# A vision tower of one layer with experts: every slot of the schedule placed anew, last chunk joined by tiles

**Trace summary.** The page is one execution under the profiler, slowest core; times in us unless marked ns, Lnnn a source line. Parts: engine busy times, 40 slices in busy tenths (PEclk is TensorE's granted clock), DMA queues, the critical chain, the costliest instruction groups (busy, mean ns, idle before and its releaser), DMA issues.

```text
span 318.2 us, 8822 instructions
## 1 busy us (share of the span) xinstructions
PE 233.6 (73%) x3343; PEld 159.5 (50%) x3343; DVE 162.3 (51%) x580; ACT 141.8 (45%) x231; POOL 181.0 (57%) x217
## 2 busy tenths in 40 slices
PE   5959878795888938786888978768888999971000
PEld 1423535463263623443645867657777777761000
DVE  6603468755956738838287555573224243444201
ACT  1543768272271730645647737445444444540000
POOL 6302626930255873477827471557777777777760
PEclk9997999997897997999969799969999999995555
DMA  6597030363064761051213242264555537433110
GB/s 68 101 186 89 8 31 14 26 272 29 36 254 56 318 182 26 9 158 37 54 49 121 57 122 55 47 179 126 140 146 144 157 97 186 109 85 81 29 41 16
DMA packets 80109, 31.34 MB, mean 98 GB/s; under 512 B 57989, under 2 KB 76998, under 8 KB 79558
## 3 DMA queue, kind: packets, MB, share of 16 engines
q1 hardware_dynamic: 75252, 17.07, 27.6%
q0 software_dynamic: 4096, 6.30, 6.8%
q10 hardware_dynamic: 722, 7.42, 5.8%
HBM read 13.47 MB, written 16.25 MB: 93 GB/s over the span
## 4 chain that ended last, share of the span: by engine, by line
PE 35%; DVE 24%; issue 11%; ACT 9%; POOL 8%; SPq 6%; DMA 4%; POOLq 0%; DVEq 0%; ACTq 0%
POOL taken L530 5%; PE b_h L759 5%; SPq L377 5%; PE b_h L760 4%; DVE probs L1022 4%; DVE smax L1018 3%; PE b_s L779 3%; PE b_y L768 3%; DMA k_diag<-kT 3%; PE b_m L668 3%; PE b_p L656 3%; PE b_t L737 2%; ACT silu L919 2%; DVE stats L995 2%; PE b_h L639 2%
## 5 line engine op out<-in xcount | busy, mean ns | idle before, releaser
L520 POOL DMA_INDIRECT pages_x<-xn_parts,slots x64 | 63.4, 991 | 24.2 <-issue 18.1
L530 POOL DMA_INDIRECT taken<-pages_y,slots x64 | 61.6, 962 | 22.5 <-issue 21.3
L493 POOL TENSOR_TENSOR rstd<-var,neg_half 128x4 f32<-128x4 f32 x16 | 16.4, 1026 | 77.2 <-DVE var L1003 77.0
L1174 DVE TENSOR_TENSOR hidden<-silu,b_h 128x512 f32<-128x512 f32 x28 | 19.2, 686 | 48.2 <-ACT silu L919 48.1
L759 PE MATMUL b_h<-w_hi,pageT 128*128 x112 | 33.9, 329 | 5.7 <-ACT pageT L913 4.5
L760 PE MATMUL b_h<-w_lo,pageT 128*128 x112 | 30.8, 298 | 0.0
L919 ACT ACTIVATE silu<-b_h 128x512 f32<-128x512 f32 x28 | 16.7, 598 | 25.4 <-PE b_h L760 25.4
L759 PEld LDWEIGHTS b_h<-w_hi,pageT 128*128 128x128 f32 x112 | 22.4, 200 | 11.3 <-issue 10.8
L913 ACT CAST pageT<-b_t 128x512 fp32r<-128x512 f32 x28 | 16.5, 588 | 22.9 <-PE b_t L737 22.9
L858 ACT ACTIVATE probs<-probs 128x992 f32<-128x992 f32 x16 | 16.5, 1032 | 19.8 <-DVE probs L1022 19.8
L760 PEld LDWEIGHTS b_h<-w_lo,pageT 128*128 128x128 f32 x112 | 22.6, 202 | 0.2
(11 more groups left out here) (144 smaller groups left out, 474.3 us busy)
## 6 DMA issues: line engine op xcount, KB each, us to landing
page_in<-pages_x SPq DMA_DIRECT2D x28, 256.0 KB, 3.0
pages_x<-w ACTq DMA_DIRECT2D x3, 2048.0 KB, 6.6
pages_y<-page_out SPq DMA_DIRECT2D x28, 128.0 KB
w<-in_L_ffn_w_dram SPq DMA_DIRECT2D x4, 512.0 KB, 8.9
patches<-in_x_dram SPq DMA_DIRECT2D x32, 32.0 KB, 2.7
pages_x<-xn_parts,slots POOLq DMA_INDIRECT x64, 2.5
pages_x<-w ACTq DMA_DIRECT2D x1, 1024.0 KB
taken<-pages_y,slots POOLq DMA_INDIRECT x64
```

The costliest lines, as they stand in the source:

```text
L520: pool.indirect_dma_start(out=pages_x[group_of(c)], out_offset=bass.IndirectOffsetOnAxis(ap=slots[:, batch_of(c), at:at + 1], axis=0), in_ ...
L530: pool.indirect_dma_start(out=taken[:, c % 3, t, k], out_offset=None, in_=pages_y[group_of(c)][0:QUAD * PAGE * quads_of(c)], in_offset=bas ...
L1174: nc.vector.tensor_tensor(hidden[:, n % 2], silu[:, n % 2], h[:, :, 1], ALU.mult).then_inc(hid_done, 1)
```

**Starting point.**

- median of 3 runs: 319.93 us (317.94 to 320.89)
- profiled execution, its own time: 319.97 us
- span of that execution: 318.2 us
- TensorE matmul busy: 233.6 us (73%)
- VectorE busy: 162.3 us (51%)
- ScalarE busy: 141.8 us (45%)
- GpSimd busy: 181.0 us (57%)
- share of the chain that ended last: PE / DVE / issue / ACT / POOL: 35% / 24% / 11% / 9% / 8%
- PE busy from 180 to 240 us, from 240 to 290 us: 49.72 of 60 us, 42.58 of 50 us
- mean granted TensorE clock, 120 to 180 us, 180 to 240 us: 0.89, 0.94 of full

**Reference program.**

```python
h = patches(x) @ W.T + b + pos_embed                      # 4 images, 1024 tokens each, 64 features
# attention over 31 neighbours at distance 2, 8 heads of 8; tokens of even and of odd place never meet
qkv = layernorm(h) @ w_qkv + b_qkv
attn = softmax(einsum('blhd,blkhd->blhk', q, k[:, nbr]) * 8 ** -0.5)
h = h + einsum('blhk,blkhd->blhd', attn, v[:, nbr]).reshape(b, l, 64) @ w_proj + b_proj
# experts: 16, hidden width 128, the best 2 of each token, their two weights scaled to a sum of 1
probs = softmax(layernorm(h) @ gate_w + gate_b)
top_probs, top_idx = top_k(probs, 2)
y_e = (silu(x @ w1[e]) * (x @ w2[e])) @ w3[e]
h = h + sum over the token's 2 experts of weight * y_e
```

**Change tried.** All slot tables have new numbers. The quads of the first group begin at slot 18 of step 7 (before: slot 56 of step 8). The waits at the end of the slot search are moved to its next call and to the page count. The last chunk is gathered on a semaphore for each tile, and joined and stored tile by tile; the other chunks are joined as before.

```diff
@@ -19,37 +19,36 @@
 PAGE, QUAD = 128, 4
 
 PE_AT = (
-    dict(score=(2, 8, 11, 20), turn_attn=9, project=16, turn_xn1=17, turn_probs=(30, 34, 39, 41), qk=30,
-         apply_probs=(31, 43, 45, 54), v=35, turn_x2=52, logits=60, patches=53, embed=63, rank=62,
-         turn_page_ids=10),
-    dict(score=(0, 5, 13, 20), turn_attn=5, project=27, turn_xn1=34, turn_probs=(24, 31, 44, 48), qk=25,
-         apply_probs=(44, 46, 48, 53), v=18, turn_x2=47, logits=53, patches=51, embed=55, rank=60,
-         turn_page_ids=25))
+    dict(score=(0, 3, 8, 9), turn_attn=5, project=16, turn_xn1=8, turn_probs=(20, 27, 41, 44), qk=16,
+         apply_probs=(37, 43, 59, 61), v=20, turn_x2=46, logits=57, patches=41, embed=52, rank=62, turn_page_ids=7),
+    dict(score=(1, 5, 6, 9), turn_attn=1, project=20, turn_xn1=29, turn_probs=(14, 21, 28, 38), qk=57,
+         apply_probs=(25, 38, 39, 50), v=32, turn_x2=40, logits=45, patches=34, embed=53, rank=61,
+         turn_page_ids=12))
 ACT_AT = (
-    dict(attn=6, exp=(8, 30), xn1=17, probs=(23, 40, 43, 56), qk=26, exp_top=4, v=(53, 54), x2=58, patches=63),
-    dict(attn=18, exp=(18, 29), xn1=33, probs=(46, 48, 49, 58), qk=46, exp_top=10, v=(18, 22), x2=54, patches=32))
+    dict(attn=13, exp=(16, 20), xn1=15, probs=(23, 35, 41, 48), qk=19, exp_top=1, v=(27, 29), x2=55, patches=44),
+    dict(attn=23, exp=(11, 24), xn1=38, probs=(20, 24, 29, 41), qk=15, exp_top=9, v=(40, 58), x2=45, patches=32))
 DVE_AT = (
-    dict(centre=(7, 25, 29, 38), count_pages=4, page_ids=17, add_attention=31, stats2=34, weigh_top=34, split_x2=43,
-         divide=51, pick_top=53, place_top=53, tokens=58, stats1=61, route=53),
-    dict(centre=(8, 9, 14, 16), count_pages=11, page_ids=23, add_attention=28, stats2=31, weigh_top=48, split_x2=45,
-         divide=57, pick_top=58, place_top=60, tokens=4, stats1=18, route=62))
+    dict(centre=(5, 10, 15, 17), count_pages=1, page_ids=10, add_attention=19, stats2=24, weigh_top=42, split_x2=27,
+         divide=54, pick_top=52, place_top=52, tokens=44, stats1=62, route=63),
+    dict(centre=(2, 8, 11, 12), count_pages=10, page_ids=12, add_attention=29, stats2=31, weigh_top=43, split_x2=43,
+         divide=53, pick_top=48, place_top=53, tokens=40, stats1=46, route=63))
 POOL_AT = (
-    dict(normalise2=4, normalise1=52),
-    dict(normalise2=37, normalise1=53))
+    dict(normalise2=7, normalise1=57),
+    dict(normalise2=56, normalise1=23))
 SP_AT = (
-    dict(patches=58, keys=58),
-    dict(patches=13, keys=36))
-ZERO_AT = ((4, 13), (6, 13), (5, 13))
-QUAD_AT = dict(turn=0, copy=5, up=6, silu=14, gate=14, flip=24, take=29, down=33, hand=35, store=58)
+    dict(patches=1, keys=42),
+    dict(patches=58, keys=20))
+ZERO_AT = ((5, 8), (6, 8), (8, 8))
+QUAD_AT = dict(turn=3, copy=8, up=11, silu=19, gate=22, flip=29, take=36, down=43, hand=44, store=64)
 
 
 GROUPS = ((0, 1), (2, 3, 4, 5), (6, 7))
 TAIL_QUAD = 16
 BATCHES = ((0, 1), (2, 3), (4, 5), (6,), (7,))
-QUADS_FROM = ((8, 56, 14), (11, 8, 19), (14, 44, 18))
-SCATTERS_FROM = ((5, 24, 6), (7, 26, 4), (8, 55, 7), (10, 40, 19), (12, 35, 16))
-GATHERS_FROM = ((12, 4, 12), (14, 62, 6), (18, 33, 4))
-COMBINE_AFTER = 18
+QUADS_FROM = ((7, 18, 21), (10, 23, 16), (16, 50, 18))
+SCATTERS_FROM = ((5, 41, 4), (7, 50, 4), (9, 23, 4), (10, 22, 15), (12, 59, 31))
+GATHERS_FROM = ((10, 62, 7), (16, 63, 6), (20, 9, 2))
+COMBINE_AFTER = 2
 EARLY = 6
 LAST_STEP = 20
 PAGES_STEP = 9
@@ -59,8 +58,8 @@
     0: dict(turn_tok=8, turn_patches=4, embed=3),
     1: dict(turn_xn1=18, qk=2, v=4, turn_patches=4, embed=2),
     2: dict(score=6)}
-HI_AT = ((2, 6), (3, 2))
-LOW_AT = ((2, 23), (3, 20))
+HI_AT = ((2, 21), (4, 1))
+LOW_AT = ((3, 32), (4, 27))
 EPS = 1e-5
 MASKED = -1e30
 
@@ -294,6 +293,7 @@
         gathered = [sem(f"gathered{n}") for n in range(3)]
         weighted, taken_added, result_made = sem("weighted"), sem("taken_added"), sem("result_made")
         stored = [sem("stored0"), sem("stored1")]
+        last_taken = [sem(f"last_taken{t}") for t in range(TILES)]
         LNS = 3
         ROUTE = 13
 
@@ -395,9 +395,14 @@
                     y_stored[n % YB], 16)
 
             def store(c):
-                sp.wait_ge(result_made, c + 1)
-                sp.dma_start(out[c // 2].rearrange("(t p g) e -> g p t e", t=TILES, g=2)[c % 2],
-                             result[:, c % 2]).then_inc(stored[c % 2], 16)
+                rows = out[c // 2].rearrange("(t p g) e -> g p t e", t=TILES, g=2)[c % 2]
+                if c < CHUNKS - 1:
+                    sp.wait_ge(result_made, c + 1)
+                    sp.dma_start(rows, result[:, c % 2]).then_inc(stored[c % 2], 16)
+                else:
+                    for t in range(TILES):
+                        sp.wait_ge(result_made, c + 1 + t)
+                        sp.dma_start(rows[:, t], result[:, c % 2, t]).then_inc(stored[c % 2], 16)
 
             sp.wait_ge(c_rows, 3)
             loads = 0
...
@@ -530,7 +535,7 @@
                 pool.indirect_dma_start(
                     out=taken[:, c % 3, t, k], out_offset=None, in_=pages_y[group_of(c)][0:QUAD * PAGE * quads_of(c)],
                     in_offset=bass.IndirectOffsetOnAxis(ap=slots[:, batch_of(c), at:at + 1], axis=0),
-                ).then_inc(gathered[c % 3], 16)
+                ).then_inc(last_taken[t] if c == CHUNKS - 1 else gathered[c % 3], 16)
 
             for i in range(LAST_STEP + 2):
                 embed, qkv, attend, finish, route = roles(i)
@@ -1103,6 +1108,7 @@
                                         ALU.mult).then_inc(weighed, 1)
 
             def find_slots(b):
+                wait(dve, ends_kept, b)
                 tiles = TILES * len(BATCHES[b])
                 n = len([m for m in range(b) if group_of(BATCHES[m][0]) == group_of(BATCHES[b][0])])
                 u, a = (room[:, 0], fill_at[:, 0]) if n == 0 else (room[:, 1], fill_at[:, 1])
...
@@ -1149,10 +1155,10 @@
                 nc.vector.scalar_tensor_tensor(room[:, 1], fresh[:, 1:], float(PAGE), over[:], ALU.mult,
                                                ALU.subtract)
                 nc.vector.tensor_tensor(fill_at[:, 1], moved[:], total, ALU.add).then_inc(ends_kept, 1)
-                dve.wait_ge(ends_kept, b + 1)
 
             def count_pages(group):
                 n, runs = pages_of(group), batches_in(GROUPS[group])
+                dve.wait_ge(ends_kept, batch_of(GROUPS[group][-1]) + 1)
                 nc.vector.tensor_scalar(ended[0:n, 0:runs], page_line[0:n, 0:runs, 1:], iota_p[0:n, 0:1], None,
                                         ALU.is_le).then_inc(ends_counted, 1)
                 dve.wait_ge(ends_counted, group + 1)
@@ -1179,7 +1185,27 @@
                 nc.vector.tensor_copy(page_out[:, n % YB].rearrange("p j e -> p (j e)"),
                                       y_bank(n)[:, 0:QUAD * E]).then_inc(y_copied, 1)
 
+            def combine_last(c):
+                dve.wait_ge(weighed, batch_of(c) + 1)
+                wait(dve, taken_added, c)
+                wait(dve, result_made, c)
+                wait(dve, stored[c % 2], 16 * (c // 2))
+                for t in range(TILES):
+                    at = place_of(c)[0] + t
+                    dve.wait_ge(last_taken[t], 32)
+                    nc.vector.tensor_tensor(taken_w[:, t], taken[:, c % 3, t],
+                                            top_w[:, batch_of(c), at].unsqueeze(2).to_broadcast([128, 2, E]),
+                                            ALU.mult).then_inc(weighted, 1)
+                    dve.wait_ge(weighted, c + 1 + t)
+                    nc.vector.tensor_tensor(taken_sum[:, t], taken_w[:, t, 0], taken_w[:, t, 1],
+                                            ALU.add).then_inc(taken_added, 1)
+                    dve.wait_ge(taken_added, c + 1 + t)
+                    nc.vector.tensor_tensor(result[:, c % 2, t], taken_sum[:, t], resid[:, c, t],
+                                            ALU.add).then_inc(result_made, 1)
+
             def combine(c):
+                if c == CHUNKS - 1:
+                    return combine_last(c)
                 dve.wait_ge(weighed, batch_of(c) + 1)
                 dve.wait_ge(gathered[c % 3], 16 * 2 * TILES * (c // 3 + 1))
                 wait(dve, taken_added, c)
```

More of the change, by code:

```diff
@@ L419, in _ @@
                         store(c)
-            for g in range(2):
-                sp.wait_ge(stored[g], 16 * CHUNKS // 2)
+            sp.wait_ge(stored[0], 16 * CHUNKS // 2)
+            sp.wait_ge(stored[1], 16 * (CHUNKS // 2 - 1 + TILES))
         @block.gpsimd
```

**Outcome.** Change in run time: +3.2%.

The changed kernel takes 328.79 us (median of 4 runs, 326.62 to 329.45) where the kernel before, timed beside it, takes 320.41 us: a ratio of 1.0317, 95% interval 1.0272 to 1.0362. It is slower by 3%. The profiled execution has a span of 327.6 us. Ratios and intervals here are taken over the executions in the faster of the two states that this program runs in, so a ratio need not be the quotient of the medians beside it.

A forecast was written before the change was run, and what follows sets the result against it. The prediction took GpSimd, issuing one indirect DMA after another every 1.25 us from 203.89 us on, to bound the kernel. Its terms 3.8 + 3.05 + 1 + 4 = 11.9 us, off 319.9, gave 308 us, range 299 to 318.

The forecast's parts named there:

- the fourth term: Last chunk's second layer norm: comes earlier through earlier queries and keys and spread page groups; 4 us, called the weakest term.
- Keys off the chain: First steps: queries and keys made at slot 16 instead of 30 save time; part of the 4 us estimate.
- Pages spread over steps 7 to 9: Eight first page groups spread over steps 7 to 9 instead of crowding step 9; part of the 4 us estimate.
- The prediction's way to the other side: Pages turned from step 7 delay attention of chunks 5 to 7, last layer norm 12 us later: 324 us; slower, chance 0.11.
- Nothing behind it can win that back, as GpSimd is full: After the last layer norm: GpSimd is full, so a 12 us later layer norm can't be made up; 324 us.
- The 3.8 and 3.05 us: GpSimd's tail: three scatters moved ahead of the last layer norm save 3.8 us; no idle before the first gather, 3.05 us.
- The 1 us of the join by tiles: End of kernel: joining the last chunk by tiles leaves a quarter of each DVE operation behind the last landing; about 1 us.

The follow-up runs named there:

- the other kernel with one store at the end: The kernel before with the patch loads of steps 0 to 8 moved from slot 58 to slot 1 on SyncE: 326.62 us, ratio 1.0134.

**Why the prediction was wrong.**

The prediction was 308 us, in a range of 299 to 318; measured were 328.8 us. It argued from GpSimd, which is full from the last chunk's second layer norm to the end, and summed four gains: 3.8 us (three scatters less behind that layer norm), 3.05 us (an idle ahead of the first gather), 1 us (the last chunk joined by tiles), and 4 us (the layer norm itself earlier).

**The main cause: the first steps.** The new order of the first four steps made the kernel slower: with these steps alone put back it took 316.9 us instead of 328.8. The step of the prediction that failed is the fourth term, the 4 us for an earlier layer norm: that layer norm came 10.41 us later (211.81 instead of 201.40 us), not 4 us earlier. SyncE now issues the next loads of patches ahead of the first spread of keys, while its queue is still full of expert weights; the four loads took 9.31 us, the scores of chunk 0 began at 32.41 instead of 29.29 us after an idle of 2.40 us, and TensorE's granted clock fell to 0.58 there and to 0.50 from 44 to 52 us. By chunk 1 the delay was 11.11 us. This one slot moved alone in the kernel before made it 326.6 us (319.8 beside it; ratio 1.013, interval 1.002 to 1.025) and its last layer norm 7.91 us later; put back alone in the changed kernel it gave 322.8 us (ratio 1.010 to before, where the changed kernel has 1.032). That slot is 50 to 70% of what the first four steps lost; the rest lies in the order of the other engines there and wasn't isolated. The prediction looked at the chain at 90 us, where the keys were spread for a chunk in the middle, and didn't look at the first spread, which has the weights ahead of it. Nor did it ask what the move of the patch loads from slot 58 to slot 1 puts ahead of what.

**Keys off the chain, hardly anything gained.** The prediction expected time from making queries and keys at slot 16 instead of 30. The mechanism happened: between 60 and 150 us the spread of the keys is on the chain before the change and isn't after. But from chunk 1 to chunk 5 the layer norms were 84.5 us apart before (66.68 to 151.16) and 86.4 us after (77.79 to 164.14). With the first four steps as before and every later slot new, the last layer norm started at 201.11 us, 0.29 us earlier than before: that is what was left of the 4 us. Something else ends last there; a link taken off one chain is worth only the distance to the next one.

**Pages spread over steps 7 to 9, no net gain or loss seen.** From chunk 4 to chunk 7 both kernels take 69.35 us. The prediction's way to the other side was that these pages hold up the attention and bring the last layer norm 12 us later, for 324 us. The size of the delay was nearly right by chance, and the cause was wrong: with the first steps put back and the pages still turned from step 7 the last layer norm starts at 201.11 us. What the move of the pages does alone, with every other slot as before, wasn't run.

**The tail stays full of GpSimd's work: right as long as its inputs are there.** "Nothing behind it can win that back, as GpSimd is full" left out that it could also lose there. In the changed kernel GpSimd waits 6.92 us for the stores of chunk 6's pages, because the third group's pages are loaded only when the second group's last quad is through: a load issued at 263.6 us, though the scatters were done at about 252.5. TensorE ran dry and then worked at half the clock until 278 us. With the third group's pages placed right behind the second's, the gathers behind them moved along and nothing else changed, the kernel took 323.9 us, without the wait.

**The 3.8 and 3.05 us: right.** These stood for three scatters fewer behind the last layer norm, and for the idle ahead of the first gather. From the start of the last layer norm to the start of the last gather it was 106.44 us before. In the three kernels with the third group's pages right behind the second's it was 98.72, 99.91 and 98.94 us, 6.5 to 7.7 us less for the 6.85 us of the sum. In the changed kernel it was 105.30 us: these gains were there, and the new wait ate most of them. The account of the change at the start of the last gather is then 10.41 us for the later layer norm, less 1.14 us for this stretch, which is the 9.27 us between 307.84 and 317.11.

**The 1 us of the join by tiles: right in its place, and not at the end.** The VectorE operations behind the last landing fell from 1.60 to 0.81 us. From the end of the last of them to the end of the span it was 6.3 us before (311.86 to 318.2) and 7.1 us after (320.50 to 327.6). It was 6.2 us in the other kernel with one store at the end, and 7.0 to 7.2 us in all six that store the last chunk in four. So the term came to nothing: from the start of the last gather to the end of the span it was 10.4 us before and 10.5 us after. Why four stores end later than one wasn't tried.

With both losses repaired the kernel took 314.3 us, inside the range, but 5.3 us less than the kernel before beside it and not 11.9: the fourth term and the 1 us are still missing. The view of GpSimd's order at the end was sound; the forecast took the first third of the program as given and put a guess on it.

**What to carry to other kernels.**

When a change moves many slots at once, compare the order on the DMA-issuing queues at the start of the program first: here loads of weights left SyncE's queue full, and what was issued next behind them, needed or not, decided when the first scores started. A delay in the first steps need not be caught up: here 11.1 us by chunk 1 were still 10.4 us at chunk 7. Nor is a gain there sure to last: with only the patch loads put behind the keys, one execution lost a lead of 5.7 us between chunk 2 and chunk 3, where a fill of zeros met a spread of keys. And where an engine works in program order, see that the loads of the next phase don't stand behind the last stores of the one before: here the third group's first quad stood 235 slots behind the last one of the second, instead of 19, and on SyncE that put its loads behind those stores and drained the pipeline.

**What the runs showed of the hardware.**

- A short idle of TensorE cost more than itself. After 2.40 us of waiting for the keys the granted clock was 0.58 for four microseconds, and 16 matmuls of scores took 3.34 instead of 1.87 us; with the patch loads moved first in the kernel before, an idle of 3.85 us went with a clock of 0.50 and scores of 3.53 us. It isn't the same in each execution: after an idle of 3.61 us at the same place, in the changed kernel with the third group's pages right behind the second's, the clock stayed at 1.00.
- An issue on SyncE's queue behind 2.5 MB of weights took 5.12 us for a load of 32 KB (the first of the four loads of patches), and 4.45 us for one of 16 KB where a key DMA stood first; later on, four loads of patches took 2.3 us together.
- Large writes on another engine's queue went with the same slowness. While the 3 MB of zeros that ScalarE had issued were on their way, the third load of patches in a row took SyncE 7.93 us to issue (103.27 to 111.20 us, in the changed kernel with the patch loads behind the keys and the third group's pages right behind the second's). The last key DMA ahead of these loads landed in 6.67 and 5.05 us where the zeros were issued about 0.2 us or less from it; in one spread of the kernel before it landed in 2.36 us. Nothing was run to part this from other causes.
- The same kernel, the one before, took 316.08 to 325.88 us in 23 executions beside the experiments, with the mean clock between 0.865 and 0.911; the longest of them had the lowest clock. A difference of 1% between two kernels can't be read from a single execution of each.
